# Layer norm sums on ScalarE in an expert attention, and a reordered masked cross attention

## The diff under test

In the expert attention VectorE's bn_stats go; ScalarE forms the sums of a group (Copy with a running sum), the negated mean, and the squares of the deviations (Square with the negated mean as bias), the squares between the scalings of the second and third block. In the masked layer all four quarters of scores are issued at once, the mask is added into an SBUF tile ms that the maxima and exponentials read, the mean and the squares move to ScalarE, the variance and the sign to Pool, and the lists of all engines are reordered.

```diff
+        ms = [sb(f"ms{u}", [P, NQ, HQ, T]) for u in range(2)] if masked else None
+        s_read = s_masked if masked else exp_done     # keys, values, scores, output wait for s_read, not exp_done
...
             def step_masked(i, par):                      # TensorE
                 do(turn_tokens, i, par, 1)
-                do(turn, i, par, -1, 1)
-                do(scores, i, par, 0, 2)
+                do(turn, i, par, -1, 2)
                 do(queries, i, par, 1)
-                do(turn, i, par, -1, 0)
                 do(turn, i, par, -1, 3)
-                do(turn, i, par, -1, 2)
+                do(values, i, par, 1)
+                do(heads, i, par, -1)
                 do(keys, i, par, 1)
-                do(heads, i, par, -1)
-                do(values, i, par, 1)
                 do(output, i, par, -1)
-                do(scores, i, par, 1, 0)
+                do(turn, i, par, 0, 0)
+                do(scores, i, par, 1, 0, NQ)
+                do(turn, i, par, 0, 1)
...
+            def mean_of(b, u):                            # ScalarE
+                act.wait_ge(x_added, b + 1)
+                nc.scalar.activation(mean[:, bass.ds(b, 1)], row(sums, b)[:, 0:1], ACT.Copy, scale=-1.0 / D).then_inc(mean_done, 1)
+            def square_of(b, u):
+                act.wait_ge(mean_done, b + 1)
+                if later(b, 1):
+                    act.wait_ge(sums_done, b)
+                nc.scalar.activation(spare[:], row(X, b), ACT.Square, bias=mean[:, bass.ds(b, 1)],
+                                     accum_out=row(sums, b)[:, 1:2]).then_inc(sums_done, 1)
             def step_masked(i, par):
+                do(exponentials, i, par, -1, 1)
+                do(copy_oT, i, par, -2)
+                do(exponentials, i, par, -1, 2)
                 do(copy_q, i, par, 0)
                 do(exponentials, i, par, -1, 3)
+                do(mean_of, i, par, -2)
+                do(copy_pT, i, par, -1, 0)
+                do(square_of, i, par, -2)
                 do(copy_xT, i, par, 1)
                 do(copy_pT, i, par, -1, 1)
                 do(exponentials, i, par, 0, 0)
-                do(copy_pT, i, par, -1, 0)
                 do(copy_pT, i, par, -1, 3)
-                do(exponentials, i, par, 0, 1)
-                do(exponentials, i, par, 0, 2)
-                do(copy_oT, i, par, -1)
...
             def deviation(b, u):                          # Pool
-                pool.wait_ge(mv_done, b + 1)
+                pool.wait_ge(sums_done if masked else mv_done, b + 1)
                 pool.sem_inc(taken, 1)
+                if masked:
+                    nc.gpsimd.tensor_tensor(row(mv, b)[:, 0:1], mean[:, bass.ds(b, 1)], minus[:], ALU.mult).then_inc(mv_done, 1)
+                    nc.gpsimd.tensor_tensor(row(mv, b)[:, 1:2], row(sums, b)[:, 1:2], share[:], ALU.mult).then_inc(mv_done, 1)
+                    pool.wait_ge(mv_done, b * 2 + 2)
...
                 if masked:
                     do(normalise, i, par, -1, 2)
                     do(normalise, i, par, -1, 3)
+                    do(add_bias, i, par, 2)
+                    do(deviation, i, par, -4)
                     do(normalise, i, par, 0, 0)
                     do(normalise, i, par, 0, 1)
+                    return
...
-                nc.vector.tensor_tensor(src[:, q], src[:, q], mneg[...], ALU.add).then_inc(s_masked[q], 1)
+                nc.vector.tensor_tensor(ms[u][:, q], src[:, q], mneg[...], ALU.add).then_inc(s_masked[q], 1)
...
             def step_masked(i, par):                      # VectorE
-                do(add_output, i, par, -2)
                 do(add_mask, i, par, 0, 0)
+                do(add_mask, i, par, 0, 2)
                 do(reciprocal, i, par, -1, 3)
                 do(maximum, i, par, 0, 0)
                 do(add_mask, i, par, 0, 1)
-                do(normalise, i, par, 2)
-                do(add_mask, i, par, 0, 2)
+                do(maximum, i, par, 0, 1)
+                do(copy_pT, i, par, -1, 2)
+                do(maximum, i, par, 0, 2)
+                do(add_mask, i, par, 0, 3)
                 do(reciprocal, i, par, 0, 0)
-                do(maximum, i, par, 0, 1)
-                do(mean_of, i, par, -2)
-                do(maximum, i, par, 0, 2)
-                do(copy_pT, i, par, -1, 2)
-                do(add_mask, i, par, 0, 3)
+                do(maximum, i, par, 0, 3)
+                do(copy_v, i, par, 1)
                 do(reciprocal, i, par, 0, 1)
                 do(copy_k, i, par, 1)
-                do(maximum, i, par, 0, 3)
-                do(copy_v, i, par, 1)
+                do(add_output, i, par, -1)
                 do(reciprocal, i, par, 0, 2)
-                do(square_of, i, par, -2)
-                do(variance_of, i, par, -2)
+                do(normalise, i, par, 2)
...
+            def measure_mean(n, g):                       # expert attention, ScalarE
+                for b in range(GB):
+                    nc.scalar.activation(spare[b][:], row(X, g * GB + b), ACT.Copy,
+                                         accum_out=sums[:, bass.ds(g * GB + b, 1)]).then_inc(summed, 1)
+                nc.scalar.activation(nmean[:, rows], sums[:, rows], ACT.Copy, scale=-1.0 / D).then_inc(nmean_done, 1)
+            def measure_squares(n, g):
+                for b in range(GB):
+                    ins = nc.scalar.activation(spare[b][:], row(X, g * GB + b), ACT.Square, bias=nmean[...],
+                                               accum_out=squares[...])
...
-                measure(n, (g - 1) % NG)                  # expert attention, VectorE: four bn_stats
```

More of the change, by code:

```diff
@@ L97, in cross_attention @@
         x_added, mean_done, sums_done, mv_done = sem("x_added"), sem("mean_done"), sem("sums_done"), sem("mv_done")
-        eps, eps_set = sb("eps", [P, 1]), sem("eps_set")
+        eps, minus, share, eps_set = sb("eps", [P, 1]), sb("minus", [P, 1]), sb("share", [P, 1]), sem("eps_set")
         eps_added, rstd_done = sem("eps_added"), sem("rstd_done")
+        s_read = s_masked if masked else exp_done
         block = ctx.enter_context(nc.Block())
@@ L129, in load @@
                 sp.wait_ge(v_done, k * 2 + u + 1)
+                sp.wait_ge(k_done, k * 2 + u + 1)
                 sp.dma_start(cT[u][:], ctxT_dram[bass.ds(k * 2 + u + 2, 1)].rearrange("o p c t -> p (o c) t")).then_inc(ctx_in[u], 16)
@@ L160, in keys @@
                 if later(b, 1):
-                    pe.wait_ge(exp_done[0], b)
+                    pe.wait_ge(s_read[0], b)
                 project(psK, 1, cT[u]).then_inc(k_done, 1)
             def values(b, u):
+                pe.wait_ge(ctx_in[u], (b - u) * 8 + 16)
                 if later(b, 1):
-                    pe.wait_ge(exp_done[1], b)
+                    pe.wait_ge(s_read[1], b)
                 for c in range(KC):
@@ L179, in scores @@
                     if later(b, 1):
-                        pe.wait_ge(exp_done[3], b)
+                        pe.wait_ge(s_read[3], b)
                 for c in range(KC):
@@ L212, in output @@
                 else:
-                    pe.wait_ge(exp_done[2], b + 2)
+                    pe.wait_ge(s_read[2], b + 2)
                 for c in range(KC):
@@ L263, in exponentials @@
                 act.wait_ge(nm_ready[q], b + 1)
-                src = psS[:].rearrange("p q (h t) -> p q h t", h=HQ)
+                src = ms[u] if masked else psS[:].rearrange("p q (h t) -> p q h t", h=HQ)
                 for j in range(HQ):
@@ L308, in _ @@
             nc.gpsimd.memset(eps[:], LN_EPS).then_inc(eps_set, 1)
-            pool.wait_ge(eps_set, 1)
+            nc.gpsimd.memset(minus[:], -1.0).then_inc(eps_set, 1)
+            nc.gpsimd.memset(share[:], 1.0 / D).then_inc(eps_set, 1)
+            pool.wait_ge(eps_set, 3)
             def normalise(b, u, q):
@@ L324, in deviation @@
                 r = rstd[:, bass.ds(b, 1)]
-                pool.wait_ge(mv_done, b + 1)
+                pool.wait_ge(sums_done if masked else mv_done, b + 1)
                 pool.sem_inc(taken, 1)
-                nc.gpsimd.tensor_tensor(r, row(mv, b)[:, 1:2], eps[:], ALU.add).then_inc(eps_added, 1)
+                if masked:
+                    nc.gpsimd.tensor_tensor(row(mv, b)[:, 0:1], mean[:, bass.ds(b, 1)], minus[:], ALU.mult).then_inc(mv_done, 1)
+                    nc.gpsimd.tensor_tensor(row(mv, b)[:, 1:2], row(sums, b)[:, 1:2], share[:], ALU.mult).then_inc(mv_done, 1)
+                    pool.wait_ge(mv_done, b * 2 + 2)
+                    pool.sem_inc(taken, 1)
+                    nc.gpsimd.tensor_tensor(r, row(mv, b)[:, 1:2], eps[:], ALU.add).then_inc(eps_added, 1)
+                else:
+                    nc.gpsimd.tensor_tensor(r, row(mv, b)[:, 1:2], eps[:], ALU.add).then_inc(eps_added, 1)
                 pool.wait_ge(eps_added, b + 1)
@@ L347, in _ @@
             pool.wait_ge(rstd_done, NB)
+            pool.wait_ge(mv_done, 2 * NB if masked else NB)
         @block.vector
@@ L370, in copy_v @@
```

(65 more changed lines are left out.)

## The computation

```python
x = x + L0_xattn(layernorm(x), ctx, ctx)          # 16 heads of 16
x = x + L0_ffn(layernorm(x))                      # 8 heads, 8 experts each, top 2: the "expert attention"
x = x + L1_xattn(ctx, ctx, layernorm(x), mask)    # 16 heads of 16, scores + mask * -1e9: the masked layer
x = x + L1_ffn(layernorm(x))                      # 8 experts, top 2, with a capacity

def layernorm(x): return (x - mean(x)) / sqrt(var(x) + 1e-5)
scores = einsum('bhsd,bhtd->bhst', qh, kh) / sqrt(16) + mask * -1e9
out = einsum('bhst,bhtd->bhsd', softmax(scores), vh)
```

## Baseline

| | |
|---|---|
| time before, median of 3 | 3192.42 us (3187.24 to 3195.83) |
| profiled execution: its own time, its span | 3192.55 us, 3190.7 us |
| busy over the span | PE 93%, DVE 73%, ACT 46%, POOL 46% |
| expert attention, 560 to 2000 us: busy of 1440 us | PE 1424.9, DVE 1129.5, ACT 487.8, POOL 576.0 |
| masked layer, 2400 to 2450 us: busy of 50 us | PE 47.35, DVE 47.16, ACT 42.43, POOL 28.56 |
| masked layer, one instruction on DVE: reciprocal, normalise into xn | 0.17 us, 0.40 us |
| one instruction on DVE: mean, square, variance | 0.14, 0.81, 0.79 us |
| on POOL: the two instructions of the deviation | 0.19 us, 0.55 us, 0.25 us between them |
| on PE: one turn of a quarter (four transposes) | 0.60 us |
| on ACT: copy of a turned quarter, copy of oT | 0.60, 0.45 us |

### One profiled run, no edit

How to read it: one execution, slowest core, us unless ns; L and a number is a source line. 1 busy time by engine, 2 the same in 40 slices (tenths; PEclk the granted TensorE clock), 3 DMA queues, 4 the chain that set the end, 5 groups by cost and what they waited for, 6 DMA issues and landing times. The chain is left out here.

```text
span 3190.7 us, 68587 instructions
## 1 busy us (share of the span) xinstructions
PE 2962.4 (93%) x18532; PEld 2461.2 (77%) x18532; DVE 2333.1 (73%) x6535; ACT 1474.0 (46%) x5220; POOL 1459.6 (46%) x1832
## 2 busy tenths in 40 slices
PE   5999799999999999999999999997999967999995
PEld 4777777777777777777777777776777755999995
DVE  5888487787777787777787777786899946555562
ACT  4888423333333333333333333332788812666663
POOL 3666534443344433344433343434455502666774
PEclk9999599999999999999999999998999958999998
DMA  2000412211222211211211122222000032333333
GB/s 88 15 15 12 162 53 73 73 66 57 73 73 73 73 69 53 73 73 73 73 72 53 69 73 73 73 73 79 14 13 13 10 106 62 84 79 80 85 66 79
DMA packets 111658, 205.59 MB, mean 64 GB/s; under 512 B 10369, under 2 KB 41346, under 8 KB 110850
## 3 DMA queue, kind: packets, MB, share of 16 engines
q1 hardware_dynamic: 91266, 175.97, 15.7%
q0 software_dynamic: 15360, 20.98, 4.0%
q10 hardware_dynamic: 4864, 6.82, 0.7%
HBM read 138.72 MB, written 31.46 MB: 53 GB/s over the span
## 5 line engine op out<-in xcount | busy, mean ns | idle before, releaser
L995 DVE SCALAR_TENSOR_TENSOR X<-ea_psE,ea_gn,X 128x256 f32<-128x256 f32 x1536 | 613.9, 476 | 40.8 <-PE ea_psE L1074 40.8
L974 DVE SCALAR_TENSOR_TENSOR raw<-ea_psE,ea_G,raw 128x128 f32<-128x128 f32 x1536 | 440.3, 342 | 27.0 <-PE ea_psE L1046 23.5
L902 POOL TENSOR_TENSOR raw<-raw 128x128 f32<-128x128 f32 x256 | 145.8, 570 | 672.3 <-DVE raw L974 672.3
L1046 PE MATMUL ea_psE<-W,xs 128*128 128x512 f32 x1536 | 409.0, 406 | 0.0
L1074 PE MATMUL ea_psE<-ea_W,ea_cs 128*128 128x512 f32 x1536 | 399.0, 406 | 9.5 <-DVE X L995 9.4
L1074 PE MATMUL ea_psE<-W,ea_cs 128*128 128x512 f32 x1536 | 399.0, 407 | 9.5 <-DVE X L995 8.9
L1046 PE MATMUL ea_psE<-ea_W,xs 128*128 128x512 f32 x1536 | 407.7, 405 | 0.0
L266 ACT ACTIVATE x_pr<-x_psS,x_nm 128x128 f32<-128x128 f32 x1024 | 367.5, 411 | 59.7 <-DVE x_nm L389 59.6
L313 POOL TENSOR_TENSOR x_pr<-x_pr,x_rr 128x512 f32<-128x512 f32 x256 | 270.3, 1066 | 251.2 <-DVE x_rr L393 251.0
L888 ACT ACTIVATE raw<-ea_psE,ea_gn 128x256 f32<-128x256 f32 x512 | 200.6, 475 | 389.8 <-PE ea_psE L1074 389.8
L1074 PEld LDWEIGHTS ea_psE<-W,ea_cs 128*128 128x128 f32 x1536 | 273.6, 188 | 100.3 <-DVE X L995 45.3
(11 more groups left out here) (189 smaller groups left out, 5646.5 us busy)
## 6 DMA issues: line engine op xcount, KB each, us to landing
xs<-xs_dram SPq DMA_DIRECT2D x66, 1024.0 KB, 5.8
ea_stage<-in_hw SPq DMA_DIRECT2D x64, 288.0 KB, 5.7
ea_W<-ea_split SPq DMA_DIRECT2D x64, 288.0 KB, 2.6
W<-ea_split SPq DMA_DIRECT2D x64, 288.0 KB, 2.6
ff_stage<-in_fw SPq DMA_DIRECT2D x32, 512.0 KB, 4.2
x_cT<-in_ctxT SPq DMA_DIRECT2D x64, 128.0 KB, 2.0
xs_dram<-ei_xs SPq DMA_DIRECT2D x32, 256.0 KB, 2.0
X<-in_x SPq DMA_DIRECT2D x4, 1024.0 KB, 11.6
```

The costliest lines, as they stand in the source:

```text
L902: nc.gpsimd.tensor_tensor(vv[b], va[b][0], va[b][1], ALU.add).then_inc(v_done, 1)
L974: ins = nc.vector.scalar_tensor_tensor(out=acc, in0=src, scalar=w, in1=acc, op0=ALU.mult, op1=ALU.add)
L995: nc.vector.scalar_tensor_tensor(out=xb, in0=src, scalar=gn[:, b, 2 * j + e:2 * j + e + 1], in1=xb, op0=ALU.mult, op1=ALU.add).then_inc(ad ...
L1046: ins = nc.tensor.matmul(out, xs[u][:, b, px, c, :], W[s][pw][:, col:col + 512], start=(k == 0), stop=(k == len(PARTS) * KC - 1))
```

## On the chip

The kernel now needs 2.9% more time.

The changed kernel takes 3286.08 us (median of 4 runs, 3282.77 to 3288.61) against 3192.43 us: ratio 1.0294, 95% interval 1.0276 to 1.0312, 93.7 us slower.

| | before | after | difference |
|---|---|---|---|
| expert attention, 63 spacings of ScalarE's first copy of a group | 1777.1 us, 28.21 each | 1720.3 us, 27.31 each | -57 us |
| masked layer, 31 spacings of the addition of the output into X | 304.4 us, 9.82 each | 454.1 us, 14.65 each | +150 us |

The account below looks back on a forecast made before the run. The prediction took a ring of waits in the masked layer as the bound: 13.7 us per block against 10, 115 us over 31 turns, less 10 us won in the expert attention, about 3297 us; range 3265 to 3345 us.

Parts of the forecast that it names:

- the direction: Whole kernel: slower, chance 0.88, against 0.09 for faster and 0.03 for within 0.3%.
- both sizes: Expert attention 10 us won; masked layer 115 us lost.
- The ring in the masked layer: Masked layer: a chain of waits from block to block sets 13.7 us per block against 10, 115 us over 31 turns.
- The 17.7 us: Expert attention: TensorE's only charged wait, on VectorE's accumulation into X, taken as the most that could be won.
- The reason given, less work on VectorE: Expert attention: taking four statistics instructions per group off VectorE shortens TensorE's wait; 10 us counted.
- The net: Whole kernel: 115 us lost less 10 us won, 105 us slower, about 3297 us.
- Its range: Whole kernel: 3265 to 3345 us, for a ring of 12.9 to 14.8 us and 0 to 15 us won in expert attention.
- The strongest way to the other side: Masked layer: the ring does not bind, ScalarE bounds a block at about 9.5 us; the whole ends at about 3167 us.

## Afterwards

### Why the direction was right and both sizes were wrong

**The main cause.** The kernel became slower because the new order closes a ring through all engines in the masked layer. Pool's add_bias for block i+2 and the deviation stand ahead of normalise (i,0); add_bias waits for VectorE's normalise of i+2, which stands behind the reciprocal for exponentials (i,2); TensorE turns (i,0) ahead of the scores of i+1; and those feed exponentials (i+1,2). The masked change costs 151.4 us (3286.08 us, against 3134.72 us with only the expert attention's change). Putting Pool's two operations back behind normalise took 132.8 us of it away (3153.27 us); moving VectorE's normalise up instead, ahead of the reciprocals, took 129.9 us (one run, 3156.23 us); it leaves the exponentials out of the ring, whose turn then measured 10.8 us.

**The ring in the masked layer, forecast at 13.7 us per block and 115 us in all: right in mechanism, too short.** A block takes 14.65 us, and 15.3 us in the steady part (25 spacings of Pool's add_bias from 2237.4 to 2620.8 us), where the kernel before took the 10 us that the forecast compared with (249 us for 25). In one turn of the changed kernel's trace, 2404.31 to 2419.90 us or 15.6 us, the terms came out so (forecast in brackets): from the exponentials, with the read of their running sum, to add_bias 1.1 us (0.8; the reciprocal also stands behind the output's addition), add_bias 0.7 (0.8), deviation 1.6 (1.6), normalise 1.1 (1.1), turn 1.05 (0.8), scores 2.1 (1.2), masks and maximum 2.25 (2.2), exponentials and copies 5.7 (5.2). The terms that were mis-sized are TensorE's and the exponentials, 1.65 of the 1.9 us between 13.7 and 15.6. TensorE idles 4.7 us in the ring, its granted clock falls to 0.50, and scores take 2.09 us and a turn 1.05 (0.60 in the kernel before); with Pool's operations put back scores take 1.15 us at a granted clock of 0.98. The forecast priced both at full clock, though its own ring contained that idle time. The Trainium skill, "TensorE: Matmul & The Clock Gate", section "What's actually happening", says that the throttled state is the default and activity releases it. This trace agrees, with 1.00 before the idle time and 0.50 after it. And the exponentials, which now read SBUF, follow one another every 0.385 us instead of 0.35 us, 0.4 us over twelve of them. No run took the clock or the exponentials alone; these shares are read from the rows.

**The expert attention, forecast at 10 us and at most 17.7 us: the step that failed.** It won 57.5 us (3134.72 against 3192.25 us). The 17.7 us were the waits charged to TensorE's matmuls, and the forecast took them as a ceiling. But the profile models the ends of matmuls, and the matmul ahead of a wait is still shown as busy while the next weight load already stands: at 1217.85 us of the kernel before the weight loads had waited 0.76 us, the matmuls by the profile only 0.32. The same waits on the weight loads sum to 86.5 us, and the 57.5 us won lie between the two sums. The Trainium skill, "Trainium Kernel Development and Optimization", section "Performance Expectations", calls matmul busy time a bad metric for how close a kernel is to roofline, because matmuls are pipelined, and names the busy share of LDWEIGHTS (the weight loads) as one of two good ones. This trace agrees: of 1440 us the matmuls were busy 1424.9 before and 1440.0 after, 1% more, and the weight loads 1131.7 and 1181.3, 4% more, while a group became 3% shorter (28.21 to 27.31 us). The reason given, less work on VectorE, was not the cause either: with bn_stats left on VectorE, but at the end of its list, the kernel took 3133.38 us. Ahead of the additions that empty the psE banks (the PSUM banks that TensorE fills) they took 1.3 us in each group, while VectorE idled 3.8 us at its start.

**The net, forecast 3297 us, came out 3286.08 us because the two misses have opposite signs**: 47 us more won in the expert attention, about 36 us more lost in the masked layer. Its range allowed at most 15 us won in the one (57.5 measured) and, with a ring of 14.8 us over 31 turns, 149 us lost in the other (151.4 measured). Both bounds were passed, and that the time still lay inside the range was luck. The direction was not: the ring costs more than the whole of what the expert attention wins.

**The strongest way to the other side** supposed a ring that does not bind and a block of 9.5 us on ScalarE. With Pool's two operations put back ScalarE is the fullest engine and works about 9.4 us per block (177.92 of 200 us for 19 blocks), as supposed. But it also waits 1.1 us per block for the turn of the last quarter, a block takes 10.42 us against 9.82 before, and the masked rewrite still costs 18.6 us (3153.27 - 3134.72). The rows show what was added to ScalarE besides that wait: the slower exponentials, 16 times 0.035 us or about 0.6 us per block, and the mean and the squares, 0.9 us. They do not simply add up, as ScalarE idled 1.5 us per block before (30.5 of 200 us); which of them weighs what was not tried by a run.

### What to carry to other kernels

When lists are reordered, follow the longest ring through the new order, wait by wait, before adding up what each engine saves: two operations too early in the list of Pool, which had time to spare, cost 133 us here. A move of one operation can also merely shorten the ring: follow it again after the edit. Price the ring's TensorE terms at the clock that its own idle time leaves. For a full TensorE read the waits of the weight loads, and before moving work to another engine try the place in the list where its own engine idles: that alone won 59 us, as much as the move.

### What the runs showed of the hardware

In these two kernels the exponential of 128 by 128, with its running sum, repeats every 0.35 us when it reads PSUM and every 0.385 us when it reads SBUF. Scores of four quarters in one go, 16 instructions, take 1.15 us at full clock, about as long as the two quarters that the kernel before issued in one go (8 instructions, 1.13 us), and 2.09 us at a granted clock of 0.50.
